# The rotated rows' transfers of a three-layer interaction network: from ScalarE's DMA queue to SP's

**Trace summary.** The page is one execution under the profiler, slowest core; times in us unless marked ns, Lnnn a source line. Parts: engine busy times, 40 slices in busy tenths (PEclk is TensorE's granted clock), DMA queues, the critical chain, the costliest instruction groups (busy, mean ns, idle before and its releaser), DMA issues. The chain is left out here.

```text
span 2553.2 us, 35583 instructions
## 1 busy us (share of the span) xinstructions
PE 2411.3 (94%) x8424; PEld 1554.9 (61%) x8424; DVE 2189.9 (86%) x1943; ACT 1405.1 (55%) x1571; POOL 2136.5 (84%) x1332
## 2 busy tenths in 40 slices
PE   0699999999999999999999999999999999999999
PEld 0366666666666666666666666666666666666655
DVE  0499898989999898898999998998989998899971
ACT  1265555655556565555556555565655555565554
POOL 6589988989989898898898998888998998876660
PEclk9899999999999999999999999999999999999999
DMA  2887778777877877788787778778777877877730
GB/s 64 178 204 201 189 190 199 199 181 198 196 201 187 195 199 186 185 198 189 189 201 195 189 190 191 198 187 198 198 188 188 198 203 169 192 200 197 183 107 0
DMA packets 164274, 466.08 MB, mean 183 GB/s; under 512 B 55160, under 2 KB 69624, under 8 KB 156541
## 3 DMA queue, kind: packets, MB, share of 16 engines
q1 hardware_dynamic: 129574, 348.37, 51.3%
q10 hardware_dynamic: 14632, 111.63, 20.1%
q0 software_dynamic: 19968, 5.15, 2.4%
HBM read 455.13 MB, written 9.84 MB: 182 GB/s over the span
## 5 line engine op out<-in xcount | busy, mean ns | idle before, releaser
L320 POOL TENSOR_TENSOR lo<-prod,hi 128x1024 fp32r<-128x1024 f32 x576 | 1380.2, 2398 | 208.7 <-ACT hi L677 158.1
L577 DVE TENSOR_TENSOR prod<-x0rep,maps 128x1024 f32<-128x1024 f32 x896 | 1062.3, 1211 | 44.7 <-DMA x0rep<-x0rows 41.5
L780 PE MATMUL ps_z<-prod,w_sb 128*128 128x512 f32 (+1 forms) x2176 | 1012.6, 595 | 14.2 <-DVE prod L557 14.2
L677 ACT ACTIVATE hi<-prod 128x1024 fp32r<-128x1024 f32 x576 | 609.8, 1059 | 533.0 <-DVE prod L577 511.5
L819 PE MATMUL ps_z<-hi,w_lo 128*128 128x512 f32 x1920 | 816.3, 425 | 5.5 <-ACT hi L677 4.1
L792 PE MATMUL ps_z<-lo,w_hi 128*128 128x512 f32 x1920 | 723.4, 463 | 54.7 <-POOL lo L320 47.6
L819 PE MATMUL ps_z<-hi,w_hi 128*128 128x512 f32 x1920 | 757.7, 395 | 0.0
L448 POOL DMA_INDIRECT emb<-tbl,ids_sb x624 | 599.6, 961 | 126.0 <-issue 95.3
L780 PEld LDWEIGHTS ps_z<-prod,w_sb 128*128 128x128 f32 (+1 forms) x2176 | 413.0, 190 | 367.1 <-issue 311.6
L677 ACT ACTIVATE hi<-ps_v 128x1024 fp32r<-128x1024 f32 x384 | 393.8, 1025 | 310.3 <-DVE ps_v L577 291.3
L792 PEld LDWEIGHTS ps_z<-lo,w_hi 128*128 128x128 f32 x1920 | 355.2, 189 | 291.9 <-issue 135.5
(11 more groups left out here) (54 smaller groups left out, 399.4 us busy)
## 6 DMA issues: line engine op xcount, KB each, us to landing
x0rep<-x0rows SPq DMA_DIRECT2D x640, 256.0 KB, 3.3
x0rep<-x0rows SPq DMA_DIRECT2D x1280, 128.0 KB, 3.4
x0rot<-x0rows ACTq DMA_DIRECT2D x186, 546.0 KB
emb<-tbl,ids_sb POOLq DMA_INDIRECT x624
x0rows<-x0stack ACTq DMA_DIRECT2D x62, 78.0 KB
x0rows<-x0stack ACTq DMA_DIRECT2D x62, 42.0 KB
x0rep<-w_split SPq DMA_DIRECT2D x1, 1920.0 KB, 8.1
logits<-logit SPq DMA_DIRECT2D x15, 128.0 KB
```

The source lines that it names most:

```text
L320: op(lo[:, split_slot(q, c, k, LOS), :, :], product_of(q, c, k), hi[:, split_slot(q, c, k, HIS), :, :].bitcast(F32), ALU.subtract).then_in ...
L577: nc.vector.tensor_tensor(out, pair(parity, j), twice(maps), ALU.mult) \
L677: nc.scalar.activation(hi[:, split_slot(q, c, k, HIS), :, :], product_of(q, c, k), ACT.Copy).then_inc(s_hi, 1)
L780: last = nc.tensor.matmul(z[:, :], w[0:rows, tile, :], x[0:rows, i, :], start=first and i == 0, stop=final and i == len(tiles) - 1)
```

**Old kernel.**

| | before |
|---|---|
| median of three runs (lowest to highest) | 2554.57 us (2538.64 to 2554.89) |
| profiled execution: its own time, its span | 2555.22 us, 2553.2 us |
| busy: TensorE, VectorE, GpSimd, ScalarE | 94%, 86%, 84%, 55% |
| granted TensorE clock | 0.997 |
| DMA queue q1 (SP's): MB, share of 16 engines | 348.37, 51.3% |
| DMA queue q10 (ScalarE's): MB, share of 16 engines | 111.63, 20.1% |
| DMA, mean over the span | 183 GB/s |

**Computes.**

```python
def _L0_rec_ref(inputs, w0, w1, w2, b0, b1, b2):
    x0 = inputs                      # (2048, 39, 16)
    xk = inputs
    for idx, (W, b) in enumerate(params):
        z = jnp.einsum('bhd,bkd,hks->bsd', x0, xk, W) + b[None, :, None]
        z = jax.nn.relu(z)           # s = 128
        if idx != n_layers - 1:
            half = z.shape[1] // 2
            xk = z[:, :half, :]
            direct.append(z[:, half:, :])
        else:
            direct.append(z)
    logit = jnp.sum(jnp.concatenate(direct, axis=1), axis=-1)
    return logit
...
e = jnp.stack([tbl_0[ids[:, 0]], ..., tbl_38[ids[:, 38]]], axis=1)
z = _L0_rec_ref(e, ...)
h = jnp.concatenate([z.reshape(z.shape[0], -1), dense_ctx], axis=1)
h = jnp.maximum(h @ W_top1 + b_top1, 0.0)
h = jnp.maximum(h @ W_top2 + b_top2, 0.0)
y = h @ W_top3
```

**Change tried.** The three transfers of rotated rows of a chunk are no longer issued by ScalarE at item 3 of the step before that chunk's layer 1 (n = c + 1). SP issues them at the end of the step ahead of that one (n = c + 2), after the ten replicated pairs of the chunk c + 1. Waits, buffers and bytes are the same.

```diff
-ROT_PLACE = 3
...
             def step(t, q):
                 c = Q * t + q
                 replicate(c + 1, (q + 1) % 2)
+                if items_of(c + 1) is not LAST_ITEMS:
+                    rotations(sp, c + 2, q % 2)
...
                     if k == place(items, STACK_PLACE) and ahead:
                         stack_copy(c + 2)
                         store_rows(act, c + 2, q % 2)
-                    if k == ROT_PLACE and more and not first:
-                        rotations(act, c + 1, (q + 1) % 2)
```

**After the run.** Slower: a run takes 2.2% more time than it did.

| | before | after |
|---|---|---|
| median of six runs (lowest to highest) | 2552.57 us (2538.64 to 2563.9) | 2608.06 us (2600.81 to 2615.46) |
| ratio to before, 95% interval | | 1.0223 (1.0198 to 1.0248) |
| profiled execution: its own time, its span | 2555.22 us, 2553.2 us | 2609.59 us, 2607.8 us |
| granted TensorE clock | 0.997 | 0.996 |
| DMA queue q1 (SP's): MB, share of 16 engines | 348.37, 51.3% | 452.37, 69.8% |

What follows compares the result with a forecast made beforehand. The prediction took TensorE as the bound, with about 48 us of idle time to win. It took half, 24 us, from 2554.6 us, giving about 2531 us, with a range of 2508 to 2558 us.

Steps and rivals of the forecast that it cites:

- The bound on the gain: TensorE, between 200 and 2400 us: busy 2151.83 of 2200 us, so at most about 48 us of idle time can be won.
- The step that VectorE would lose 80 to 100 us of waits: VectorE's waits for rotated (79.8 us) and replicated rows (36.6 us): earlier issue removes most of the first, some of the second.
- in one queue the rotated rows would no longer hurt the pairs: On SP's queue, rotated rows should no longer overtake replicated pairs, so some of VectorE's 36.6 us wait for replicated rows goes.
- The step that half of TensorE's 48 us would be won: TensorE's idle time between 200 and 2400 us: half taken as won, 24 us, as little of VectorE's gain lies on the path.
- the rival that it named for it: SP's queue: rotated rows delay later pairs, or SP stalls at the store's semaphore; 0.5 us per step, about 2586 us; slower 0.10.

**Why the prediction was wrong.**

The prediction said 2531 us (2508 to 2558), a gain of 24 us; measured were 2608.06 us, a loss of 55.5 us (ratio 1.0223, 1.0198 to 1.0248).

**The main cause.** A tile is four steps, and in one of them ScalarE spreads the table rows that GpSimd's small DMAs have gathered. The transfers of rotated rows go out 2 to 3 us earlier, and in one step of four that puts them ahead of the last of these gathers. The time from that gather's issue to the spread rose from 5.4 to 10.2 us on the mean of 14 tiles, and ScalarE's wait for the gathers from 6.4 to 74.7 us (200 to 2400 us of the trace). The roundings that ScalarE has to do behind the spread come late, and the low parts that GpSimd makes from them for TensorE come late too: TensorE's waits for them rose from 44.0 to 75.7 us. That this is the cause was shown by holding the transfers back in that one step only, all else as changed: 1.0015 (0.999 to 1.0039), and by changing that one step only: 1.0188 (1.0149 to 1.0228). With the spread moved three items later in both kernels, so that the late gather hurts nobody, the change costs 1.0122 / 1.0093 = 1.003 (about 0.997 to 1.009, estimated from the two intervals). So most of the 2.2%, and perhaps all of it, came through this wait.

**The bound on the gain was right, as a bound.** The prediction took TensorE as the limit, with 48 us idle of 2200 us. Step lengths of 36.0 us, below which none fell in the steady part, came up both before and after.

**The step that VectorE would lose 80 to 100 us of waits failed first.** It lost 8 us: the wait for rotated rows fell from 79.8 to 40.0 us, that for replicated pairs rose from 36.6 to 68.4 us. The prediction held that in one queue the rotated rows would no longer hurt the pairs. Why the pairs' wait rose isn't settled.

**The step that half of TensorE's 48 us would be won failed next.** TensorE's idle time rose to 82 us. The step lengths that the late spread doesn't touch stayed at 38.50 and 36.84 us against 38.64 and 36.90. With the transfers on SP's queue at the old time VectorE waited 53 us more for both kinds of rows than before and the time was 1.0005 (0.9976 to 1.0033). VectorE has 194 us of idle time in 2200; its short waits for rows can be taken from that. The prediction mapped a wait of VectorE to one of TensorE with no row that ties them.

**What was left out sank it.** The sum held no term for any other user of the DMA engines. The prediction gave slower a chance of 0.10, and the rival that it named for it, later pairs or SP itself held up by 0.5 us a step (2586 us), was the wrong one: with the transfers held back in one step of four alone, VectorE's waits for pairs were 78.5 us, more than in the changed kernel, and the time was back at 1.0015. The third stream, GpSimd's gathers, had no term, though the list of waits before had it: ScalarE waited for them in 8 of the 14 tiles of the stretch, 6.4 us in total, so they landed with hardly any slack. A delay of the last gather then falls on ScalarE nearly in full: 4.8 us (10.2 instead of 5.4) over 14 tiles is 67 us, and the wait rose by 68.3 us. Not all of it reaches the end: the loss of 2.2% is some 48 us in these 2200.

**Queue and time are two changes.** Moving the transfers to SP's queue at the old time costs nothing that can be seen (1.0005). Moving them three items earlier on ScalarE's own queue costs 17.9% (1.1746 to 1.184), with 506.7 us of VectorE's waits for replicated pairs; there they go out about 1.5 us before SP has issued its last pair, in the changed kernel 0.3 us behind it. The prediction treated both as one gain.

Why the small gathers suffer is open; their packets fit one reading. By the profile's queues, the 9,672 packets that left ScalarE's queue carry 104.01 MB, 10.8 KB each on the mean, and GpSimd's 19,968 carry 5.15 MB, 0.26 KB each. The Trainium skill ("DMA: Bandwidth & Descriptors", section "Queues, rings and completion order") has each DMA engine go round the queues packet by packet, finishing one before it turns to the next; by that, a gather of small packets stands behind a large one at each turn, whichever queue sent it. The traces agree in one point: with the rotated rows ahead of it, the last gather takes 10.2 us from issue to spread when they come from SP's queue and 10.5 us when they come from ScalarE's. No run here shows the turns themselves.

**What to carry to other kernels.**

Before you send a large transfer earlier, list every transfer that was issued in the gap that it jumps over, also the small ones of other engines, and ask for each who waits for it and with what slack; a wait of under 1 us that recurs can mark a transfer without slack. A new queue and a new time of issue are two changes: price and test them apart. When an edit removes a wait but the total stays, compare the lengths of the single steps, since the edit may have moved a cost to the step next to it.

**What the hardware showed that was not expected.**

- Overlap can be a cliff. The rotated rows sent three items earlier from ScalarE's queue, ahead of the last replicated pair on SP's, made the kernel 17.9% slower, and the pairs' transfers took up to 19.9 us to land between 200 and 2400 us, the median 4.4 us (after: up to 7.1 us, median 3.8; before: up to 5.2 us, median 3.3). TensorE's mean granted clock was 0.926 in that run (1 is 2.4 GHz; before: 0.997); it was busy 1877.65 of the 2200 us, with waits of up to 9.4 us between. Why these transfers take so long to land isn't shown.
- Code order can cost more than the change under test. With the transfers on ScalarE in only one of the loop's four steps the kernel loaded 151 packets of instructions instead of 87, ScalarE stood up to 9.4 us just behind the loop's jump, and that step took 44.8 us instead of 36.9. The kernels with these transfers on ScalarE in none, three and four of the steps loaded 86 or 87 packets and had no such step. That the load is what ScalarE waits for is the likely reading and has no run of its own. The Trainium skill ("Runtime: NRT & Kernel Launch", section "Instruction fetch mechanics") says that a taken branch to a target outside the two pages held forces a fetch before execution goes on; the place of this stall agrees, but no run here shows which page boundary moved.
